# Which pair of PSUM banks holds the exponential stage, the value products, the second sign stage and the products of the input

### What does this kernel compute?

```python
# 32 batches of 256 rows and 128 columns, 16 heads of 8
xn = layernorm(x)
q, k, v = heads(xn @ Wq + bq), heads(xn @ Wk + bk), heads(xn @ Wv + bv)
scores = normed(q) @ normed(k).T / temp          # per head, 256 x 256
vals, idx = top_k(scores, 64)                     # of each row
attn = scatter(softmax(vals), idx)                # zero elsewhere
out = (attn @ v) @ Wo + bo
gate = sigmoid(xn @ Wg + bg)
result = x + gate * out + (1 - gate) * xn + xn @ sign(Wf).T
```

### What does the change do?

One table is changed. It says which of the three tiles a job writes; the waits follow from it.

```diff
-SLOT = {"c3": 1, "t": 0, "c0": 0, "x": 2, "f": 1, "c1": 2, "c2": 0, "v": 2}
+SLOT = {"c3": 1, "t": 0, "c0": 0, "x": 1, "f": 2, "c1": 1, "c2": 0, "v": 2}
```

### Where does the old version spend its time?

How to read it: one execution, slowest core, us unless ns; L and a number is a source line. 1 busy time by engine, 2 the same in 40 slices (tenths; PEclk the granted TensorE clock), 3 DMA queues, 4 the chain that set the end, 5 groups by cost and what they waited for, 6 DMA issues and landing times. The chain is left out here.

```text
span 2017.8 us, 69773 instructions
## 1 busy us (share of the span) xinstructions
PE 1595.7 (79%) x21949; PEld 1247.7 (62%) x21950; DVE 1672.7 (83%) x3809; ACT 1526.3 (76%) x2198; POOL 1504.2 (75%) x4113
## 2 busy tenths in 40 slices
PE   2367889989889989999989899889998888766322
PEld 1245677777667767777767777767777767654211
DVE  5321799999999999999999999999999999897555
ACT  2355788888888888888898888888888988653310
POOL 5565788888888888888888888888888888785200
PEclk9855999999999999999999999999999999895555
DMA  1211111111111111111111111111111110000010
GB/s 34 79 56 50 58 50 49 51 46 50 53 53 53 53 53 53 53 41 48 53 52 50 47 48 49 50 53 43 53 53 53 53 53 11 11 8 7 13 57 26
DMA packets 87093, 92.18 MB, mean 46 GB/s; under 512 B 7072, under 2 KB 82400, under 8 KB 82400
## 3 DMA queue, kind: packets, MB, share of 16 engines
q1 hardware_dynamic: 85344, 90.02, 13.1%
q10 hardware_dynamic: 1664, 1.05, 0.2%
HBM read 45.95 MB, written 41.16 MB: 43 GB/s over the span
## 5 line engine op out<-in xcount | busy, mean ns | idle before, releaser
L629 PE MATMUL slot<-q_stack,k_stack 128*128 (+1 forms) x5120 | 816.9, 291 | 192.4 <-DVE mask_d L1201 126.4
L857 ACT ACTIVATE mask_a<-slot 128x1024 bf16<-128x1024 f32 x768 | 764.0, 1025 | 110.0 <-PE slot L629 98.6
L629 PEld LDWEIGHTS slot<-q_stack,k_stack 128*128 (+1 forms) x5120 | 485.2, 100 | 418.9 <-issue 179.1
L1152 DVE MAX8 top<-p_sel 128x8 f32<-128x256 f32 x1024 | 387.4, 419 | 43.0 <-issue 40.3
L1201 DVE TENSOR_SCALAR mask_d<-slot 128x1024 bf16<-128x1024 f32 x256 | 310.8, 1214 | 66.2 <-PE slot L629 64.0
L660 PE MATMUL p_sel<-k_stack,q_stack 128*128 (+1 forms) x1024 | 267.3, 284 | 26.5 <-DVE top L1152 22.4
L663 PE MATMUL p_sel<-neg_ident,mask_d 128*128 128x128 bf16 x2048 | 268.4, 227 | 0.0
L640 PE MATMUL p_cnt<-half_bf,mask_a 128*128 128x1 bf16 x6144 | 232.2, 164 | 14.9 <-ACT mask_a L857 14.3
L640 PEld LDWEIGHTS p_cnt<-half_bf,mask_a 128*128 128x128 bf16 x6144 | 216.9, 97 | 27.4 <-ACT mask_a L857 15.7
L663 PEld LDWEIGHTS p_sel<-neg_ident,mask_d 128*128 128x128 bf16 x2048 | 206.8, 101 | 17.0
L680 PE MATMUL slot<-v_parts,p_hi 128*128 (+1 forms) x2048 | 159.3, 178 | 34.5 <-DVE p_lo L1218 18.5
(11 more groups left out here) (254 smaller groups left out, 3247.2 us busy)
## 6 DMA issues: line engine op xcount, KB each, us to landing
k_stack<-parts_scratch SPq DMA_DIRECT2D x32, 576.0 KB
q_stack<-parts_scratch SPq DMA_DIRECT2D x96, 192.0 KB
parts_scratch<-parts SPq DMA_DIRECT2D x64, 192.0 KB, 2.2
value_scratch<-v_parts SPq DMA_DIRECT2D x32, 200.0 KB, 2.1
q_stack<-thrT SPq DMA_DIRECT2D x320, 12.0 KB
x_in<-in_L_attn_x SPq DMA_DIRECT2D x32, 128.0 KB, 2.2
base_scratch<-base_r SPq DMA_DIRECT2D x32, 128.0 KB, 1.8
gate_scratch<-gate_r SPq DMA_DIRECT2D x32, 128.0 KB, 1.7
```

The lines of the kernel that those rows point to most:

```text
L629: mm = pe.matmul(slot[SLOT[st]][:, hh * 512 + kt * S:hh * 512 + (kt + 1) * S], operand(k_stack, st, h, kt * P, P), operand(q_stack, st, h, ...
L857: act.activation(mask_a[j][:, :, :, :].rearrange("p a t s -> p (a t s)"), slot[SLOT[C[j]]][:, :], ACT.Sign).then_inc(s_mask[j].sem, 1)
L1152: ins = dve.max(top8[gp // 4][:, qt, hp, :], p_sel[:, qt * S:(qt + 1) * S])
```

### What were the times without the change?

| | before |
|---|---|
| median of 3 runs | 2020.66 us |
| the profiled execution's own time | 2019.75 us |
| its span in the profile | 2017.8 us |
| TensorE (PE) busy | 1595.7 us, 79% |
| VectorE (DVE) busy | 1672.7 us, 83% |
| ScalarE (ACT) busy | 1526.3 us, 76% |
| GpSimd (POOL) busy | 1504.2 us, 75% |
| mean granted TensorE clock | 0.901 |
| `mask_d` (L1201) | 256 times, 1214 ns each |
| PE idle before L629, and what ended most of it | 192.4 us, DVE `mask_d` 126.4 us |

### Did it help?

The kernel now needs 14.9% more time.

The kernel with the new table took 2322.61 us (median of 4 runs, 2311.57 to 2327.68) against 2020.74 us before: 1.149 times as long, 95% interval 1.145 to 1.153. That is 302 us more, where 127 us were forecast.

The account below looks back on a forecast made before the run. A loop between VectorE and TensorE was taken to set the time. Delays of about 5 us an iteration, one fifth perhaps absorbed by VectorE's gaps, left some 4 us times 32 iterations, 128 us: 2148 us, range 2085 to 2195.

Parts of the forecast that it names:

- `x` moves out of the shadow of `mask_d`: TensorE, steps 1 to 7: `x` waits for `mask_d`, `f` queues behind; 0.2 to about 1.1 us later per step.
- A new wait of the value products for the thresholding: TensorE: the value products `v` wait for VectorE's thresholding of `f`, adding a few tenths of a us in some steps.
- Existing gaps of VectorE may take up one fifth: VectorE: its idle gaps may absorb one fifth of about 5 us an iteration, leaving some 4 us.
- The new wait of `c3` for the second sign stage: TensorE: costs nothing, because a count ahead of `c3` already waits for the same.
- The way to the other side: `x` finds other shadow, `f` and `c3` start earlier, half of 110 us returns: 1965 us; chance of over 0.3% faster 0.04.

### Why was the prediction wrong in size: the value products' wait was put at tenths?

The main cause of the 302 us is two new waits of TensorE of about equal size, each some 4.4 to 5 us in a turn of the loop (one iteration of eight steps), which took 53.3 us before: `x` (the small products of the input and the output projection) now waits for the mask `mask_d` of VectorE, and the value products now wait for VectorE's thresholding of the same step. On top of them TensorE's code was loaded again at 13 of the 23 jumps back of its loop, 59 us in all.

- **`x` moves out of the shadow of `mask_d`, ahead of `f`, the scores of the exponential stage: right, and about right in size.** The sum was about 5 us an iteration, nearly all of it for this. With that wait alone put into the kernel before, in the 24 turns of its loop, it took 2193.3 us, 172.7 us more. The profiled execution had 11 code reloads; at 4.8 us each the wait itself cost 106 us (by that execution's own span) to 120 us (by the median of four), or 4.4 to 5.0 us a turn.
- **A new wait of the value products for the thresholding costs "a few tenths in some steps": the step that failed.** With this wait alone put into the kernel before it took 2126.0 us, 105 us more, or 4.4 us in each of 24 turns. The timeline of the kernel before had the number. In its steps 4, 5 and 6 the value products began 0.53 to 0.54 us before the thresholding of the same step ended, in steps 1, 7 and 3 0.49, 0.29 and 0.20 us before, and in steps 0 and 2 0.19 and 0.15 us after; in the kernel after they begin 0.25 to 0.31 us after its end in every step (medians of 24 turns). Summed over the eight steps their start moved by 4.3 us against the thresholding. I had taken step 2, where they waited 0.35 us before and after alike, for the rule.
- **"Existing gaps of VectorE may take up one fifth": not borne out.** The delay of the value products goes on to the scores of `c3` behind them on TensorE, and to `mask_d`, which is made from these: in the steps 0 to 6 it began 1.5 to 1.9 us after the value products before, and 1.4 to 1.6 us in the kernel after (medians). There was little slack: with that wait alone the idle time of `mask_d` rose from 49.1 to 109.3 us in the 1500 us from 300 to 1800 us. Put together, in a kernel whose loop lay 150 instructions later, the two waits cost 221 us, some 7 us of them for those instructions; alone they cost 211 to 225 us in sum.
- **The new wait of `c3` for the second sign stage costs nothing: borne out by the program, and consistent with the runs.** A count at the end of each step stands ahead of `c3` on TensorE and waits for the same mask. The old table with the two waits above has turns of 61.4 to 62.8 us, the new table with its code shifted 60.7 to 63.1 us, so nothing is left over for it.
- **TensorE's code: not thought of.** The new table puts two more wait instructions into its loop. At 13 jumps back TensorE stood still for 4.3 to 5.0 us while two packets of code came in; seven more came over the rest of the turn. Moving the loop 150 instructions later, with nothing else changed, took this away, and the kernel took 2263.1 us.
- **Iterations outside the loop.** Between the profiled executions of the kernels before and after lie 301 us. 266 us of them fall into the 24 turns of the loop (1279.4 and 1545.8 us), 35 us into what stands ahead of it and behind it; that part was not tried by itself.

The way to the other side, by which half of the 110 us wait of `f` for `mask_d` would come back, did not come about: the wait moved to `x`, in seven of eight steps, and is as long there (113.2 us in the same 1500).

The lower clock is part of these costs and was not separated from them. The mean granted clock over the loop was 0.97 of full speed before, 0.91 in the kernel after, 0.92 in that with its loop shifted, and 0.94 with either wait alone. In one of the turns of the kernel after it fell from 2.4 to 1.2 GHz at 1052.26 us and rose again at 1055.68 us. Ahead of the fall TensorE had waited 0.62 us for the thresholding, until 1050.70 us, and had then run without a pause; its wait for `mask_d` came later, at 1052.8 us. So over 1052 to 1056 us the mean is 0.57; in the same step of the kernel before it was 1.00. These are the answers for 1024 to 1027 us of the kernel before and 1052 to 1056 us of the kernel after (length, then busy time and count of PE, PEld, DVE, ACT and POOL, then the clock):

```profile
1024.00:1027.00 3.00, 3.00 (x29) 2.04 (x27) 2.67 (x10) 2.88 (x5) 2.68 (x11) 1.00 0.00 0
```

```profile
1052.00:1056.00 4.00, 3.46 (x16) 2.26 (x16) 1.32 (x2) 1.82 (x3) 0.99 (x5) 0.57 0.00 0
```

With the value products' wait alone, the products of step 6 (f32, 128x256) took 528 ns each between 1000 and 1600 us where they took 380 before, and VectorE's wait for them rose from 6.7 to 30.9 us in the 1500 us: in 18 of the 24 turns all products of `x` in this step together took some 2.2 us in place of 1.4 us. In the kernel after that was so in 4 turns, with 2.5 us.

### What carries over to other kernels?

When buffers are dealt out anew, write down for every job who now has to finish before it, and compare the start of that job with the end of its new predecessor in the trace, in every step of a period and not in one. A job that is issued early to run in another engine's shadow must not share a buffer with what casts the shadow, since all that is issued behind it waits too. After any edit to a large loop, even one of waits only, look at the packets of the code queue and for idle stretches at the jump back: here two more instructions in the kernel before, with nothing to wait for, cost 5.4%.

### What did the runs show of the hardware?

TensorE's code can be loaded again at the jump back of a loop. Three kernels, by packets on the code queue and idle stretches of over 4 us in the loop: before 51 and none; with two more instructions in the loop 258 and 23 in 24 turns; the new table 168 and 13. Each stretch goes with nine packets of 16 KB and costs about 4.8 us. Two of the packets fall into the stretch and seven into the rest of the turn (in the kernel after two between 1069 and 1074 us, seven between 1074 and 1131 us). The Trainium skill, page "Runtime: NRT & Kernel Launch", section "Instruction fetch mechanics", says that code comes in blocks of 16 KiB, and that a taken branch to a place outside the current window of two such blocks has to wait for a fetch. The packet size (1.91 MB in 117 packets) and the place of the stretches agree. The kernel before does not: its loop has 1676 instructions of TensorE in the trace, where the section counts 256 to a block, and at none of its 23 jumps back did a packet come in. The same section calls the crossing of a block's boundary mostly hidden; the seven later packets agree, since a turn with a reload took 58.0 us against 53.3 us with the two added instructions, no more than the stretch at its start (4.7 us in the mean).

What decides whether the start of the loop is still held stays open in part. A shift of the loop by 150 instructions cured it, so its place in the program matters. But the new table with three waits left out has exactly as many instructions of TensorE in its loop, and ahead of it, as the kernel before, and it still reloaded 13 times; the kernel with the wait of `x` alone has that same count too and reloaded 11 times, while the kernel before and the one with the value products' wait alone, again with that count, never did. So neither the length nor the place is enough by itself. That the timing of the waits in the loop plays a part would fit, and was not tested.
